# Attention on one chip: low products and key sums grouped by sixteen steps, longer rings, a doubled sum tile, later first loads of the last stage

## The diff under test

Low products and key sums are taken for sixteen steps, one block, at a time instead of eight; both rings have twenty tiles instead of twelve. The sum tile `ysa` is doubled; the fold of a block and its last add come sixteen steps later or nearly so, the fold directly behind the next block's `evac_a`. The second half's bias is added at step 51 of a pair instead of 43, and the pair's store comes one block later. Of the last stage's operands, 2 and 7 are loaded in the last block but one and 4 and 3 after the last group; of the weights, four before the last block and the rest after the last group.

```diff
--- before.py
+++ after.py
@@ -26,10 +26,10 @@
 NS = H * NQB * NKP
 SPH = NQB * NKP
 NBLK = H * NQB
-G = 8
+G = 16
 LA = 3
 LB = 4
-PRING = 12
+PRING = 20
 NPC = 24
 
 
@@ -256,12 +256,12 @@
         qh = [sb(f"qh{i}", 8 + 32 * i, [128, NQ], BF) for i in range(2)]
         ql = [sb(f"ql{i}", 12 + 32 * i, [128, NQ], BF) for i in range(2)]
         vh = [sb(f"vh{i}", 16 + 32 * i, [128, 32, 128], BF) for i in range(2)]
-        pat = (24, 28, 56, 196, 128, 132, 136, 140, 80, 84, 88, 92)
+        pat = (24, 28, 56, 196, 64, 68, 72, 76, 128, 132, 136, 140, 80, 84, 88, 92, 96, 100, 104, 108)
         p32 = [sb(f"p32{i}", o, [128, 1024], F32) for i, o in enumerate(pat)]
         pup = [b[:].bitcast(BF).rearrange("p (n two) -> p n two", two=2) for b in p32]
-        ysa = sb("ysa", 60, [128, 512], F32)
+        ysa = [sb(f"ysa{i}", o, [128, 512], F32) for i, o in enumerate((60, P + 4.5))]
         ysb = sb("ysb", 62, [128, 512], F32)
-        lat = (144, 146, 148, 150, 152, 154, 156, 158, 112, 114, 116, 118)
+        lat = (144, 146, 148, 150, 188, 190, 192, 194, 152, 154, 156, 158, 112, 114, 116, 118, 120, 122, 124, 126)
         plo = [sb(f"plo{i}", o, [128, 1024], BF) for i, o in enumerate(lat)]
         csb = [sb(f"csb{i}", 160 + 2 * i, [128, 512], F32) for i in range(2)]
         rzb = sb("rzb", 164, [128, NQ], F32)
@@ -790,15 +790,17 @@
 
             def evac_a(n):
                 scalar.wait_ge(s_A, n + 1)
-                if n >= 1:
-                    scalar.wait_ge(s_o, n)
-                scalar.activation(out=ysa[:], in_=acc[2 * n % 3], func=AF.Identity).then_inc(s_ya, 1)
+                if n >= 2:
+                    scalar.wait_ge(s_o, n - 1)
+                scalar.activation(out=ysa[n % 2][:], in_=acc[2 * n % 3], func=AF.Identity).then_inc(s_ya, 1)
 
             def fold_half(n):
                 h = n // NQB
                 mine, other = 64 * (h % 2), 64 - 64 * (h % 2)
                 scalar.wait_ge(s_ab, n + 1)
-                scalar.activation(out=ysb[mine:mine + 64, :], in_=ysa[other:other + 64, :],
+                if n >= 1:
+                    scalar.wait_ge(s_o, n)
+                scalar.activation(out=ysb[mine:mine + 64, :], in_=ysa[n % 2][other:other + 64, :],
                                   func=AF.Identity).then_inc(s_ys, 1)
 
             def a_bias(p, half):
@@ -810,15 +812,13 @@
             for i in range(NS):
                 if i % NKP == 3 and i >= NKP:
                     evac_a(i // NKP - 1)
+                    if i >= 2 * NKP:
+                        fold_half(i // NKP - 2)
                 exps(i)
-                if i % NKP == 11 and i >= NKP:
-                    fold_half(i // NKP - 1)
-                if i >= 2 * SPH:
-                    if i % (2 * SPH) == 35:
-                        a_bias(i // (2 * SPH) - 1, 0)
-                    if i % (2 * SPH) == 43:
-                        a_bias(i // (2 * SPH) - 1, 1)
+                if i >= 2 * SPH and i % (2 * SPH) in (35, 51):
+                    a_bias(i // (2 * SPH) - 1, i % (2 * SPH) // 51)
             evac_a(NBLK - 1)
+            fold_half(NBLK - 2)
             fold_half(NBLK - 1)
 
             def first_copy(q):
@@ -1220,7 +1220,7 @@
             def join_ab(n):
                 vector.wait_ge(s_ya, n + 1)
                 vector.wait_ge(s_BC, (n + 1) * NKP // G)
-                vector.tensor_tensor(out=ysa[:], in0=acc[(2 * n + 1) % 3], in1=ysa[:],
+                vector.tensor_tensor(out=ysa[n % 2][:], in0=acc[(2 * n + 1) % 3], in1=ysa[n % 2][:],
                                      op=ALU.add).then_inc(s_ab, 1)
 
             def join(n):
@@ -1230,7 +1230,7 @@
                 if p >= 2:
                     vector.wait_ge(s_ost[p % 2], 16 * (p // 2))
                 vector.tensor_tensor(out=ob[p % 2][mine:mine + 64, qb * 512:(qb + 1) * 512],
-                                     in0=ysa[mine:mine + 64, :], in1=ysb[mine:mine + 64, :],
+                                     in0=ysa[n % 2][mine:mine + 64, :], in1=ysb[mine:mine + 64, :],
                                      op=ALU.add).then_inc(s_o, 1)
 
             def z_inv(p):
@@ -1256,8 +1256,8 @@
                         evac_sums(i // NKP - 1)
                     if i % NKP == 7:
                         join_ab(i // NKP - 1)
-                    if i % NKP == 13:
-                        join(i // NKP - 1)
+                    if i % NKP == 9 and i >= 2 * NKP:
+                        join(i // NKP - 2)
                 if i >= 2 * SPH:
                     p, r = i // (2 * SPH) - 1, i % (2 * SPH)
                     if r == 16:
@@ -1266,6 +1266,7 @@
                         a_norm(p, (r - 27) // 4)
             evac_sums(NBLK - 1)
             join_ab(NBLK - 1)
+            join(NBLK - 2)
             join(NBLK - 1)
 
             def second_sum(q):
@@ -1663,10 +1664,6 @@
                 sync.wait_ge(s_ah, 2 * (p + 1))
                 sync.dma_start(out=OB_s[p], in_=ob[p % 2][:]).then_inc(s_ost[p % 2], 16)
 
-            for P in (2, 7, 4, 3):
-                ld_op(0, P)
-            for u in range(8):
-                ld_use(u)
 
             def st_zp(n):
                 h, qb = divmod(n, NQB)
@@ -1703,9 +1700,14 @@
                     sync.wait_ge(s_BC, (h * SPH) // G)
                     for P in (1, 6, 5):
                         ld_op(0, P)
-                if n >= 8 and n % 8 == 3:
+                if n >= 8 and n % 8 == 4:
                     st_ob(n // 8 - 1)
                 st_zp(n)
+                if n == NBLK - 2:
+                    for P in (2, 7):
+                        ld_op(0, P)
+                    for u in range(4):
+                        ld_use(u)
                 if n % 8 == 7:
                     z_gather(n // 8)
                 if n % 8 == 7 and n < NBLK - 1:
@@ -1713,6 +1715,10 @@
 
             sync.wait_ge(s_ost[0], 16 * (DC // 2))
             sync.wait_ge(s_BC, NS // G)
+            for u in range(4, 8):
+                ld_use(u)
+            for P in (4, 3):
+                ld_op(0, P)
             for u in range(8, RING):
                 ld_use(u)
             ld_pt(0, 0)
```

## The program it belongs to

```python
xn = layernorm(x)                                   # x: (4, 4096, 1024) f32
qkv = einsum('bnc,dc->bnd', xn, qkv_w) + qkv_b      # 16 heads of 64
attn = softmax(einsum('bhqd,bhkd->bhqk', q, k) * 64 ** -0.5)
a = einsum('bhqk,bhkd->bhqd', attn, v)
x = x + (a @ proj_w.T + proj_b) + ffn(xn)           # ffn: top 2 of 8 experts, gelu, mean
```

## Where the time went without the edit

| what | before |
| --- | --- |
| median of 3 runs | 3316.47 us (3311.94 to 3709.29) |
| profiled execution, time | 3310.66 us |
| profiled execution, span of the slowest core | 3309.0 us |
| TensorE (PE) busy | 3220.4 us, 97% |
| VectorE (DVE) busy | 2203.9 us, 67% |
| ScalarE (ACT) busy | 1623.0 us, 49% |
| chain that ended last, by engine | PE 84%, DVE 5%, DMA 5% |
| low splits `plo<-p`, 1024 of them | 1190.8 us busy, 1217 ns mean of one |
| exponentials `p<-ps_s`, 1024 of them | 1133.5 us busy, 1115 ns mean of one |
| weights of the last stage, `wr<-WS_s`, 256 KB | 2.7 us from issue to landing |
| operands of the last stage, `op<-XO_s`, 1024 KB | 8.0 us from issue to landing |

### Profiler output for the unedited kernel

One profiled execution on the slowest core, in us unless ns is written; L12 is line 12 of the kernel. 1 busy time (PEld: TensorE's weight loads), 2 busy tenths in 40 slices (PEclk: granted clock), 3 DMA queues, 4 the chain that ended last, 5 costly groups with the idle time before them and its releaser, 6 DMA issues.

```text
span 3309.0 us, 66956 instructions; the slowest of 8 cores (3288.4 to 3309.0 us)
## 1 busy us (share of the span) xinstructions
PE 3220.4 (97%) x25736; PEld 1440.6 (44%) x25736; DVE 2203.9 (67%) x2397; ACT 1623.0 (49%) x1744; POOL 174.2 (5%) x141
## 2 busy tenths in 40 slices
PE   7899999989989999999999999999999999999999
PEld 2344444434434444444444444444444444444444
DVE  6445556554667887878888878787787536535463
ACT  3222223222367777777777777777777403112230
POOL 1222222211100000000000000000000000000000
PEclk8999999999999999999999999999999999999999
DMA  7376476666851021210212102121110543683342
GB/s 220 106 210 174 136 219 186 169 168 182 220 159 40 3 66 40 54 53 3 65 40 54 53 16 58 35 54 53 23 58 28 183 125 102 180 249 115 102 137 96
DMA packets 222117, 350.11 MB, mean 106 GB/s; under 512 B 27864, under 2 KB 140504, under 8 KB 215920
## 3 DMA queue, kind: packets, MB, share of 16 engines
q1 hardware_dynamic: 217072, 329.03, 35.6%
q0 software_dynamic: 4736, 16.80, 1.9%
HBM read 234.98 MB, written 110.78 MB: 104 GB/s over the span
## 4 chain that ended last, share of the span: by engine, by line
PE 84%; DVE 5%; DMA 5%; issue 2%; SPq 2%; ACT 1%; DVEq 0%; ACTq 0%
PE ps_s L508 21%; PE ps_a L529 10%; PE ps_c L561 7%; PE ps_s L612 5%; PE ps_s L616 5%; PE ps_s L614 5%; PE ps_a L551 5%; PE ps_x L529 5%; PE ps_x L551 2%; PE ps_s L481 2%; PE ps_s L483 2%; PE ps_s L482 2%; DMA ST_s<-st 1%; SPq L1525 1%; PE ps_a L616 1%
## 5 line engine op out<-in xcount | busy, mean ns | idle before, releaser
L1208 DVE SCALAR_TENSOR_TENSOR plo<-p 128x1024 bf16<-128x1024 f32 x1024 | 1190.8, 1217 | 332.3 <-ACT p L788 331.1
L788 ACT ACTIVATE p<-ps_s,nsh 128x1024 f32<-128x1024 f32 x1024 | 1133.5, 1115 | 429.5 <-PE ps_s L508 417.7
L529 PE MATMUL ps_a<-p,vh 64*128 64x512 bf16 x2752 | 631.3, 385 | 8.7 <-DMA vh<-V_s 6.9
L529 PE MATMUL ps_x<-p,vh 64*128 64x512 bf16 x1344 | 411.1, 385 | 1.0 <-issue 1.0
L508 PE MATMUL ps_s<-qh,kh 64*128 64x512 bf16 x2048 | 400.1, 377 | 4.6 <-ACT p L788 3.5
L508 PE MATMUL ps_s<-qh,kl 64*128 64x512 bf16 x2048 | 401.5, 376 | 0.0
L508 PE MATMUL ps_s<-ql,kh 64*128 64x512 bf16 x2048 | 400.4, 375 | 0.0
L612 PE MATMUL ps_s<-op,wr 128*128 128x512 bf16 x800 | 303.2, 379 | 3.8 <-DVE qb L1275 2.9
L616 PE MATMUL ps_s<-op,wr 128*128 128x512 bf16 x800 | 303.2, 379 | 0.0
L614 PE MATMUL ps_s<-op,wr 128*128 128x512 bf16 x800 | 303.2, 379 | 0.0
L529 PEld LDWEIGHTS ps_a<-p,vh 64*128 64x128 bf16 x2752 | 196.8, 94 | 167.5 <-issue 29.9
(11 more groups left out here) (249 smaller groups left out, 4294.3 us busy)
## 6 DMA issues: line engine op xcount, KB each, us to landing
wr<-WS_s SPq DMA_DIRECT2D x280, 256.0 KB, 2.7
WS_s<-wos SPq DMA_DIRECT2D x20, 1024.0 KB, 7.1
xn<-xN SPq DMA_DIRECT2D x32, 512.0 KB, 9.2
xt<-xT SPq DMA_DIRECT2D x16, 1024.0 KB, 17.7
V_s<-vt SPq DMA_DIRECT2D x16, 1024.0 KB, 4.6
vh<-V_s SPq DMA_DIRECT2D x16, 1024.0 KB, 11.5
WS_s<-woa SPq DMA_DIRECT2D x20, 768.0 KB, 4.6
op<-XO_s SPq DMA_DIRECT2D x14, 1024.0 KB, 8.0
```

The source lines that it names most:

```text
L529: op = tensor.matmul(dst, vh[h % 2][rows, kp + 16 * j], pup[i % PRING][rows, j * 512:(j + 1) * 512, 1], start=(kp == 0 and j == 0), stop=( ...
L788: scalar.activation(out=p32[i % PRING][:], in_=ps_s[i % 2][:], func=AF.Exp, scale=0.125, bias=nsh[:, h // 2:h // 2 + 1]).then_inc(s_p32, 1)
L1208: vector.scalar_tensor_tensor(out=plo[i % PRING][:], in0=p32[i % PRING][:], scalar=PSCALE, in1=pup[i % PRING][:, :, 1], op0=ALU.mult, op1= ...
```

## Forecast, written ahead of the run

TensorE sets attention's pace, but VectorE's splits would miss the sixteen-step group's deadline. Terms -13 + 32 + 7 - 8 + 2 = +20 us, taken as +14: 3330 us, range 3298 to 3348.

## On the chip

The kernel now needs 0.97% more time.

The changed kernel is slower: 3344 us (3343.59, 3343.72, 3345.53) against 3312 us of the kernel before (3307.67, 3311.94, 3316.47), ratio 1.0097, 95% interval 1.0074 to 1.012, so about +1%.

A forecast was written before the change was run, and what follows sets the result against it.

The forecast's parts named there:

- One change of column tiling less per block, -13 us: Attention, TensorE: joining two low groups saves one column-tile change and back, 0.2 us in each of 64 blocks, 13 us less.
- TensorE waits 0.5 us a block, +32 us, and +7 us for normalisations: Attention: VectorE needs 18.5 us after a group, TensorE 18.0; +32 us over 64 blocks, perhaps 1 us more in seven.
- ScalarE's copies no longer hold TensorE up, -8 us at most: Attention: ScalarE's two extra copies move under the group and cost nothing; the wait they caused before goes, at most 8 us.
- The last stage's late loads land in time, 2 us allowed: Last stage: loads of 2.7 us for weights and 8.0 for operands land within the first products' time; +2 us allowed.
- From the sum of +20 down to +14: Whole kernel: the terms sum to +20 us; as the DVE (VectorE) terms are tight sums, +14 is taken.
- The rival: Attention: VectorE keeps pace, its splits only 0.5 us per block earlier; 13 and 8 us saved, 3296 us; no separate chance given.

## Afterwards

### Why the prediction was off in size

The forecast was 3330 us, +14; measured is +32 us (3344 against 3312). Direction and main mechanism held; the size did not, and two terms and one deduction failed.

**The main cause of the measured outcome is VectorE's deadline.** A low group of sixteen steps can start only when VectorE has split the exponentials of the whole block. During the group TensorE makes no scores and ScalarE no exponentials, so VectorE runs dry (5.6 us idle). From the group's end it takes 2.65 us until the first new split and 15.8 us for twelve splits, a copy and two adds, 18.4 us together, longer than the 18.0 us of TensorE's sixteen steps. TensorE waited 34.5 us for splits in the changed kernel and not at all before. With the group at eight steps and all else as changed, the kernel took 3311 to 3314 us, within 5 us of the kernel before (3309 us in the same series); with only VectorE's two adds moved under the group, 3308 us; with VectorE's copy of the key sums made twice, 0.78 us of needless work in front of the deadline, each block grew by 0.78 us and the kernel by 57 us. The late loads of the last stage are the smaller cause: with the first weights loaded ahead of stores and operands the kernel took 3334 and 3341 us. That edit takes away the first of two waits for weights; the rest of their price below is read from the trace of the changed kernel.

Step by step:

- **One change of column tiling less per block, -13 us: right.** The saving is there but hidden in the changed kernel. With VectorE's adds moved under the group, a block takes 25.23 us against 25.43 before, and the 62 blocks of attention 12.7 us less. The Trainium skill, page "TensorEngine Tiling (Array Packing)", section "Key Properties", says that changing the tiling mode drains TensorE. The trace agrees in that it has a gap at each change, of about 0.1 us.
- **TensorE waits 0.5 us a block, +32 us, and +7 us for normalisations: right.** VectorE's chain from the group's end to the last split was forecast at 18.5 us, with 2.65 us until the first split; the trace shows 2.65 us and blocks 0.45 and 0.69 us above TensorE's own 25.23. The 62 blocks of the changed kernel against those of the one with the adds moved: 1609.57 - 1575.29 = 34.3 us, 39 forecast.
- **ScalarE's copies no longer hold TensorE up, -8 us at most: wrong, it is 0.** The kernel before took 25.43 us for a usual block, which is TensorE's 25.23 and the 0.2 us of the tiling change. With the copies moved as in the changed kernel but groups of eight, the usual block takes 25.44 us, so nothing was won by moving them. Four blocks before took longer, 26.8 to 29.2 us, with gaps of TensorE of 1.0 to 1.7 us for which the profile names no releaser. Three of them are there too with groups of eight and the copies moved (26.8, 26.9, 28.1 us), none in the changed kernel; what they are stays open.
- **The last stage's late loads land in time, 2 us allowed: wrong, it is 11 us.** The weights of the very first product were issued only after the store of the key sums, which waits for VectorE's copy, and after two operands of 1024 KB. TensorE waited 3.89 us for them and 2.91 us for later ones. And in this kernel each of the two waits was followed by a stretch in which every product took twice its time: 5.2 us for twelve products instead of 2.6, and later eight products with 1.7 us lost. 3.9 + 2.6 + 2.9 + 1.7 = 11.1 us. Landing times of 2.7 and 8.0 us were read as if the requests were made early enough and alone in the queue.
- **From the sum of +20 down to +14: wrong.** VectorE's terms were called tight sums, and 6 us were taken off for that. Nothing in the profile asked for it. The sum of +20 was already 12 us short, and this added 6 us to the miss.

With the terms as measured the sum is -13 + 34 + 11 = +32; the spans differ by 33.0 us.

The rival, that VectorE keeps pace since it is idle a third of the time and has only half a microsecond to win, is refuted by the kernel in which VectorE copies the key sums twice: the time of the second copy shows in full in every block.

### What to carry to other kernels

Grouping work to save a switch also groups what must be ready before it. Count, for the engine that feeds the group, the time from its first possible input after the group to the group's next start, and everything it does in between; its busy share over the span says nothing on that. Work of such an engine that has no deadline belongs under the group, where it is starved anyway: that gave some 35 us back here, though the kernel is not shown to be faster than before.
Ask of a late load not how long it takes but which wait stands ahead of its request; and reckon that a wait of TensorE of some microseconds may cost more than its length (6.8 us of waits cost 11.1 us here).

### What the runs showed of the hardware that was not expected

Many waits of TensorE of 2.5 to 4 us were followed by products at half rate, others were not. The timeline of TensorE in the changed kernel at the last stage's first product, and the windows around it (length, busy us and count of TensorE, its weight loads, VectorE, ScalarE and GpSimd, then the granted clock, DMA share, GB/s):

```profile
2581.60 0.63 PE L529 MATMUL ps_a<-p,vh 64*128 64x512 bf16 x4
2586.12 0.58 PE L612 MATMUL ps_x<-op,wr 128*128 128x512 bf16 x1 [3.89 <-DMA wr<-WS_s]
2586.50 0.63 PE L614 MATMUL ps_x<-op,wr 128*128 128x512 bf16 x1
2586.93 0.63 PE L616 MATMUL ps_x<-op,wr 128*128 128x512 bf16 x1
...
2590.76 0.63 PE L616 MATMUL ps_x<-op,wr 128*128 128x512 bf16 x1
```

```profile
2580.00:2585.00 5.00, 2.23 (x20) 0.81 (x16) 5.00 (x5) 3.03 (x3) 0.00 (x0) 1.00 0.96 345
2585.00:2590.00 5.00, 3.88 (x10) 1.40 (x11) 1.63 (x2) 0.00 (x0) 0.00 (x0) 0.52 0.41 158
2590.00:2595.00 5.00, 5.00 (x52) 1.75 (x54) 0.00 (x0) 1.23 (x2) 0.00 (x0) 0.79 0.00 0
```

The granted clock falls from 1.00 to 0.52 once TensorE has waited, that is from 2.4 to 1.2 GHz, and the products start 0.43 us apart instead of 0.215. After the second wait (2.91 us, to 2611.24) six products ran at full rate first, and only then eight at 0.43 us: the fall can come behind the work's return. The Trainium skill, page "TensorE: Matmul & The Clock Gate", section "Wait — 56ns, not 53.3ns?", gives 426.7 and 215.7 ns from start to start of products of 512 columns at the two clocks; the trace agrees, with 0.43 and 0.215 us.

In attention the same engine waited up to 1.8 us before the low groups, 53 times, and the granted clock of 1500 to 2000 us stayed at 1.00. So the many short waits cost only their length, and the two long ones 1.6 times theirs.

The length of the wait alone does not decide. With VectorE's copy made twice, seven waits of 2.55 us stood before low groups; after four of them the granted clock of the next 8 us was 0.79 to 0.84 and the group took 8.8 to 9.0 us, after three it was 1.00 and the group took 7.3 us. In the last stage a wait of 3.8 us (with the adds moved) was followed by six products at half rate, one of 2.7 us there by seven and one of 3.1 us (with the copy made twice) by eight. One of 2.8 us (with the copy made twice) and one of 3.3 us (with groups of eight) were followed by none, and the granted clock stayed at 1.00. In the kernel before, two gaps of 1.73 us stood in attention; after one, in the block of 29.2 us, the granted clock of the next 8 us was 0.79, after the other 1.00.
